# Attention mixing: the second kind of score goes into TensorE as fp32, its score matmuls move into another group's mixing, and the regrouping transfers change order

**Profile.** The page is one execution under the profiler, slowest core; times in us unless marked ns, Lnnn a source line. Parts: engine busy times, 40 slices in busy tenths (PEclk is TensorE's granted clock), DMA queues, the critical chain, the costliest instruction groups (busy, mean ns, idle before and its releaser), DMA issues. The chain is left out here.

```text
span 4457.0 us, 135391 instructions
## 1 busy us (share of the span) xinstructions
PE 3662.0 (82%) x47461; PEld 1917.8 (43%) x47461; DVE 3591.8 (81%) x7397; ACT 2742.7 (62%) x4675; POOL 3006.9 (67%) x2031
## 2 busy tenths in 40 slices
PE   7880388888888888888888888888888888849998
PEld 4550144434443443444444444444444444426665
DVE  5668389979987898899889888998899898936665
ACT  1220277767776776677667666776777667726665
POOL 1115277777777787777778877877778777825555
PEclk9895599999999999999999999999999999969999
DMA  3441487877887878788778878787888878737885
GB/s 97 120 121 21 108 182 179 183 189 179 182 184 183 182 179 191 173 181 183 183 183 185 181 178 187 178 184 181 187 183 184 193 175 183 177 113 185 193 198 136
DMA packets 430149, 753.46 MB, mean 169 GB/s; under 512 B 216071, under 2 KB 336824, under 8 KB 362568
## 3 DMA queue, kind: packets, MB, share of 16 engines
q1 hardware_dynamic: 395400, 713.07, 68.3%
q0 software_dynamic: 28608, 33.86, 4.0%
q10 hardware_dynamic: 6016, 5.08, 0.4%
HBM read 123.85 MB, written 94.18 MB: 49 GB/s over the span
## 5 line engine op out<-in xcount | busy, mean ns | idle before, releaser
L911 POOL TENSOR_TENSOR p_f_l<-p_by_query,p_f_h 128x1024 f16<-128x1024 f32 x1024 | 2166.3, 2137 | 661.6 <-DVE p_f_h L1140 650.4
L995 ACT COPY p_by_head<-p_ps_s 128x1024 f32<-128x1024 f32 x512 | 516.3, 1008 | 494.3 <-PE p_ps_s L1377 462.4
L1140 DVE CAST p_f_h<-p_by_query 128x1024 f16<-128x1024 f32 x1024 | 798.3, 820 | 24.9 <-DMA p_by_query<-p_by_head 24.9
L1377 PE MATMUL p_ps_s<-p_keys,p_q_s 96*32 96x512 f16 x8192 | 655.0, 397 | 198.2 <-ACT p_by_head L995 124.7
L1039 ACT ACTIVATE p_p<-p_ps_a,p_st 128x512 f32<-128x512 f32 x1024 | 700.6, 690 | 140.9 <-DVE p_st L1149 127.1
L1144 DVE TENSOR_REDUCE p_mx<-p_ps_a 128x1 f32<-128x512 f32 x1024 | 698.8, 682 | 25.8 <-PE p_ps_a L1397 11.5
L1192 DVE COPY p_pt<-p_ps_t 128x1024 f32<-128x1024 f32 x512 | 621.2, 1213 | 63.1 <-PE p_ps_t L1410 62.9
L1410 PE MATMUL p_ps_t<-p_ident,p_p 128*128 128x128 f32 x4096 | 585.1, 288 | 83.0 <-DVE p_q_s L1237 56.3
L1410 PEld LDWEIGHTS p_ps_t<-p_ident,p_p 128*128 128x128 f32 x4096 | 461.8, 146 | 322.0 <-issue 206.7
L1006 ACT ACTIVATE p_dd<-p_by_query 128x1024 f32<-128x1024 f32 x512 | 544.0, 1062 | 0.0
L1397 PE MATMUL p_ps_a<-p_dd,p_mixer 64*64 64x512 f32 x4096 | 533.9, 596 | 0.0
(11 more groups left out here) (212 smaller groups left out, 5436.1 us busy)
## 6 DMA issues: line engine op xcount, KB each, us to landing
p_by_query<-p_by_head SPq DMA_DIRECT2D x4096, 128.0 KB, 2.4
p_wt<-weights_d SPq DMA_DIRECT2D x78, 512.0 KB, 4.2
p_rows<-sorted_d SPq DMA_DIRECT2D x39, 520.0 KB, 6.8
p_q_s<-parts_d SPq DMA_DIRECT2D x384, 32.0 KB, 1.8
p_keys<-parts_d SPq DMA_DIRECT2D x24, 512.0 KB, 7.6
h_d<-p_hc SPq DMA_DIRECT2D x64, 128.0 KB, 1.7
v_d<-p_vs SPq DMA_DIRECT2D x64, 128.0 KB, 1.9
parts_d<-p_qt_hi SPq DMA_DIRECT2D x64, 128.0 KB, 2.4
```

The lines of the kernel that those rows point to most:

```text
L911: nc.gpsimd.tensor_tensor(f_l[:, k, kind], by_query[:, t, kind], f_h[:, k, kind], ALU.subtract).then_inc(fl_done.sem, 1)
L995: nc.scalar.copy(by_head[:, pb, hq, 0], ps_s[:]).then_inc(d_out.sem, 1)
L1140: nc.vector.tensor_copy(f_h[:, k, kind], by_query[:, t, kind]).then_inc(fh_done.sem, 1)
L1377: last_mm = pe.matmul(ps_s[i * HD:(i + 1) * HD, mh], q_s[:, g // 4, kind, g % 2 * 4 + i, g // 2 % 2 * HD:(g // 2 % 2 + 1) * HD], keys[:, g ...
```

**Old kernel.**

| what | value |
|---|---|
| time, median of 3 runs | 4484.33 us (4477.88 to 4487.42) |
| the profiled execution's own time | 4458.91 us |
| its span in the profile | 4457.0 us |
| TensorE matmul busy over the span | 3662.0 us (82%) |
| VectorE busy | 3591.8 us (81%) |
| ScalarE busy | 2742.7 us (62%) |
| GpSimd busy | 3006.9 us (67%) |
| GpSimd, `f_l` (1024 instructions) | 2166.3 us |
| VectorE, `f_h` (1024 instructions) | 798.3 us |
| regrouping transfers | 4096 of 128 KB, 2.4 us from issue to landing |

**Task.**

```python
dots = jnp.einsum('bhnd,bhmd->bhnm', q, k)
attn_eucl = dots * scale
attn_riem = dots ** 2 * riem_scale
attn_grass = jnp.einsum('bhnd,bhmd->bhnm', qgr, kgr) ** 2 * grassman_scale
a = jnp.concatenate([attn_eucl, attn_riem, attn_grass], axis=1)
...                                  # a scale and a shift per plane
a = jnp.einsum('oc,bcnm->bonm', conv_w, a) + conv_b[None, :, None, None]
a = jax.nn.softmax(a, axis=-1)
out = jnp.einsum('bhnm,bhmd->bhnd', a, v)
```

**Change tried.** The second kind (kind 1 of the scores, squared on ScalarE) is no longer cast and split: TensorE mixes it in one fp32 set straight from `by_query`, in place of three fp16 sets. VectorE casts and GpSimd subtracts the first kind alone. `mixed` waits for the transfer, not for `dd`, at its start; `dd` is waited for later. The kind 1 score matmuls of group g+4 now run inside the mixing of g, after its third set and ahead of the once-a-block work, where before those of g+5 ran at the end of group g. The eight transfers of a group go out in another order of (i, hq).

```diff
@@ -651,10 +651,10 @@
         pm = m.sb("pm", [3 * HD, H, HD], F16)
         by_head = m.sb("by_head", [P, 2, 2, 2, 2, 512])
         by_query = m.sb("by_query", [P, 4, 2, 2, 512])
-        f_h = m.sb("f_h", [P, 2, 2, 2, 512], F16)
-        f_l = m.sb("f_l", [P, 2, 2, 2, 512], F16)
-        mix_h = m.sb("mix_h", [P, 3, P // 2], F16)
-        mix_l = m.sb("mix_l", [P, 3, P // 2], F16)
+        f_h = m.sb("f_h", [P, 2, 2, 512], F16)
+        f_l = m.sb("f_l", [P, 2, 2, 512], F16)
+        mix_h = m.sb("mix_h", [P, P // 2], F16)
+        mix_l = m.sb("mix_l", [P, P // 2], F16)
         dd = m.sb("dd", [P, 2, 2, 512])
         hb = m.sb("hb", [P, 1, C])
         hx = m.sb("hx", [P, 1, C])
@@ -725,8 +725,8 @@
         g_out = m.count("g_out")
         turned_in = [m.count(f"turned_in{t}", 16 * H) for t in range(4)]
         dd_done = m.count("dd_done")
-        fh_done = m.count("fh_done", 2)
-        fl_done = m.count("fl_done", 2)
+        fh_done = m.count("fh_done")
+        fl_done = m.count("fl_done")
         h_in = m.count("h_in", 16)
         mix_gate = m.ctx.enter_context(nc.semaphore("p3_mix_gate"))
         mx_done = m.count("mx_done")
@@ -814,9 +814,8 @@
                 if free:
                     sp.wait_ge(mix_mm.sem, mix_mm.done(blk * NG + g - 4))
                     sp.sem_inc(pass_s, 1)
-                for i in range(4):
-                    for hq in range(2):
-                        sp.dma_start(by_query[hq * 4 + i::H, t], by_head[i * HD + slot:(i + 1) * HD:2, pb, hq]).then_inc(turned_in[t].sem, 16)
+                for i, hq in ((0, 0), (2, 1), (0, 1), (2, 0), (1, 0), (3, 1), (1, 1), (3, 0)):
+                    sp.dma_start(by_query[hq * 4 + i::H, t], by_head[i * HD + slot:(i + 1) * HD:2, pb, hq]).then_inc(turned_in[t].sem, 16)
 
             def work(b, nb, blk, follow, first=False, enter=False, last=False):
 
@@ -907,8 +906,7 @@
                 if second:
                     pool.wait_ge(mix_mm.sem, mix_mm.done(s - 2))
                 pool.wait_ge(fh_done.sem, fh_done.done(s))
-                for kind in range(2):
-                    nc.gpsimd.tensor_tensor(f_l[:, k, kind], by_query[:, t, kind], f_h[:, k, kind], ALU.subtract).then_inc(fl_done.sem, 1)
+                nc.gpsimd.tensor_tensor(f_l[:, k], by_query[:, t, 0], f_h[:, k], ALU.subtract).then_inc(fl_done.sem, 1)
 
             def spread_of(blk, after):
 
@@ -1120,8 +1118,8 @@
                 for kind in range(3):
                     link(nc.vector.tensor_tensor((mixer, shifter)[w][:, kind], cw[:, w, kind].unsqueeze(2).broadcast_to([P, H, OC]),
                                                  mask[:, 0].unsqueeze(1).broadcast_to([P, H, OC]), ALU.mult))
-            link(nc.vector.tensor_copy(mix_h[:], mixer[:].rearrange("p k o n -> p k (o n)")))
-            nc.vector.tensor_tensor(mix_l[:], mixer[:].rearrange("p k o n -> p k (o n)"), mix_h[:], ALU.subtract
+            link(nc.vector.tensor_copy(mix_h[:], mixer[:, 0].rearrange("p o n -> p (o n)")))
+            nc.vector.tensor_tensor(mix_l[:], mixer[:, 0].rearrange("p o n -> p (o n)"), mix_h[:], ALU.subtract
                                     ).then_inc(set_up.sem, 1)
             dve.wait_ge(shift_mm.sem, 1)
             link(nc.vector.tensor_tensor(const[:], ps_t[:, 0, 0:1], conv_b[:], ALU.add))
@@ -1136,8 +1134,7 @@
                 dve.wait_ge(turned_in[t].sem, turned_in[t].done(m))
                 if second:
                     dve.wait_ge(mix_mm.sem, mix_mm.done(s - 2))
-                for kind in range(2):
-                    nc.vector.tensor_copy(f_h[:, k, kind], by_query[:, t, kind]).then_inc(fh_done.sem, 1)
+                nc.vector.tensor_copy(f_h[:, k], by_query[:, t, 0]).then_inc(fh_done.sem, 1)
 
             def maximum(s, g, x):
                 dve.wait_ge(mix_mm.sem, mix_mm.done(s))
@@ -1378,24 +1375,25 @@
                                             keys[:, g % 2 * 4 + i, mh * 512:(mh + 1) * 512], start=True, stop=True)
                 last_mm.then_inc((d_mm, g_mm)[kind].sem, 1)
 
-            def mixed(s, g, second, between):
+            def mixed(s, g, m, second, between):
 
                 if second:
                     pe.wait_ge(p_done.sem, p_done.done(2 * s - 3))
-                pe.wait_ge(dd_done.sem, dd_done.done(s))
+                pe.wait_ge(turned_in[g % 4].sem, turned_in[g % 4].done(m))
                 pe.wait_ge(fh_done.sem, fh_done.done(s))
                 pe.sem_inc(mix_gate, 1)
-                high, low, k = f_h[:, g % 2], f_l[:, g % 2], g % 2
-                for n, (w, f) in enumerate(((mix_h[:, 0], high[:, 0]), (mix_l[:, 0], high[:, 0]), (mix_h[:, 2], high[:, 1]), (mix_l[:, 2], high[:, 1]),
-                                            (mixer[:, 1].rearrange("p o n -> p (o n)"), dd[:, k]), (mix_h[:, 0], low[:, 0]), (mix_h[:, 2], low[:, 1]))):
-                    if n == 5:
+                by_kind = mixer[:].rearrange("p k o n -> p k (o n)")
+                for n, (w, f) in enumerate(((mix_h, f_h[:, g % 2]), (mix_l, f_h[:, g % 2]), (by_kind[:, 2], by_query[:, g % 4, 1]),
+                                            (by_kind[:, 1], dd[:, g % 2]), (mix_h, f_l[:, g % 2]))):
+                    if n == 3:
                         between()
+                        pe.wait_ge(dd_done.sem, dd_done.done(s))
                         pe.wait_ge(fl_done.sem, fl_done.done(s))
                         pe.sem_inc(mix_gate, 1)
                     for x in range(2):
                         for mh in range(2):
                             last_mm = pe.matmul(ps_a[mh * 64:(mh + 1) * 64, g % 2, x], w[x * 64:(x + 1) * 64], f[x * 64:(x + 1) * 64, mh],
-                                                start=(n == 0), stop=(n == 6))
+                                                start=(n == 0), stop=(n == 4))
                 last_mm.then_inc(mix_mm.sem, 1)
 
             def transposed(s, g, second, held):
@@ -1467,9 +1465,12 @@
                 for g in range(NG):
                     s = blk * NG + g
                     ahead = None if last and g >= NG - 5 else (blk, g + 5) if g < NG - 5 else (blk + 1, g + 5 - NG)
+                    behind = None if last and g >= NG - 4 else (blk, g + 4) if g < NG - 4 else (blk + 1, g + 4 - NG)
                     s2 = s - 2 if g > 1 or not first else None
 
                     def between():
+                        if behind:
+                            scores(*behind, 1, False)
                         if g == 1 and not first:
                             weighted(blk - 1)
                         if g == 2 and not first:
@@ -1488,13 +1489,11 @@
                         held = (new_lo, 2 * blk + 2 + g - 3)
                     elif g in (1, 2, 5, 6, 7) and not first:
                         held = ({1: ot2_done, 2: delta_done, 5: xr_done, 6: logit_done, 7: picked_done}[g], blk - 1)
-                    mixed(s, g, g > 1 or not first, between)
+                    mixed(s, g, 2 * blk + g // 4, g > 1 or not first, between)
                     if ahead:
                         scores(*ahead, 0, False)
                     if g or not first:
                         transposed(s - 1, (g - 1) % NG, g > 1 or not first, held)
-                    if ahead:
-                        scores(*ahead, 1, False)
 
             made_ready(0, 0, 0, 1, None)
 
@@ -1502,7 +1501,8 @@
             made_ready(1, 1, 0, 0, None)
             for g in range(5):
                 scores(0, g, 0, g == 0)
-                scores(0, g, 1, False)
+                if g < 4:
+                    scores(0, g, 1, False)
             blocks(pe, body)
             transposed(NB * NG - 1, NG - 1, True, None)
             weighted(NB - 1)
```

**Estimate beforehand.** VectorE was taken as the old bound, TensorE as the new one at 5.92 us a group; with 0.35 us of waits, 6.27 us, so 0.37 x 512 = 190 us less: 4295 us, likely between 4190 and 4420.

**Effect.** Change in run time: -3.5%.

| | before | after |
|---|---|---|
| time, median | 4484.59 us (4477.88 to 4487.42) | 4325.40 us (4323.71 to 4334.55) |
| ratio, 95% interval | | 0.9651 (0.9634 to 0.9669) |
| span of the profiled execution | 4457.0 us | 4321.8 us |
| one group, mean in the attention | 2800 us / 422 = 6.64 us | 2700 us / 426 = 6.34 us |

The kernel became 159 us faster, 3.5%. The group lost 0.30 us, and 0.30 x 512 = 154 us, so nearly all of the gain lies in the attention's groups.

What follows compares the result with a forecast made beforehand.

Steps and rivals of the forecast that it cites:

- VectorE is the bound: Attention before the change: VectorE runs its casts back to back, 5.79 us of a 6.64 us group, so its order of work bounds.
- the subtraction is off the path: Attention: removing one of two GpSimd subtractions, 2.14 us a group, wins nothing, as GpSimd already waits 519 us for the casts.
- TensorE rises to 5.92 us a group and becomes the limit: Mixing: one fp32 set (0.86 us) for three fp16 sets (0.64) adds 0.22 us; TensorE then limits the group.
- The transfers still fit: Regrouping starts later, but a group's transfers take 4.93 us and fit in 6.27; the new order gets no gain.
- the 92 us that score matmuls wait for ScalarE's copies: Attention: moving kind 1 scores should take away some of this 92 us wait.
- 0.37 us of a possible 0.72: Attention group: at most 0.72 us can be won, of which 0.37 arrives, 190 us over 512 groups.
- the 0.35: TensorE's waits fill 0.94 us a group; an estimated 0.35 us of these stay after the change.

**Why the prediction came out right, and where its steps failed.**

The forecast was 190 us less and 159 us came; the direction and its main reason held, three of the steps did not, and their errors partly cancel.

**The main cause.** VectorE's order of work, with GpSimd behind it, set the old pace; taking the second cast and the second subtraction away freed it. With both put back as unread extra work, and TensorE's work left as the change has it, the kernel took 1.0206 of the old time instead of 0.9651. With that relief alone, without the moved score matmuls and the new transfer order, it took 0.9698. TensorE felt GpSimd through VectorE and not directly: in 2800 us of before its matmuls waited 210 us for VectorE, and those that read `f_l` were idle 0.4 us before them:

```profile
L1397 PE MATMUL p_ps_a<-p_f_l,p_mix_h 64*64 64x512 f16 x3384 | 268.9, 393 | 0.4
```

In 2700 us of after, the waits for VectorE are 86 us.

**"VectorE is the bound" was right, but "the subtraction is off the path" was wrong.** I priced VectorE's relief at the cast, 0.82 us a group, and gave nothing for GpSimd's subtraction because GpSimd waits 519 us for VectorE. An engine with idle time can still hold another one. VectorE's busy time fell by 1.46 us a group, not 0.82. Operations of 2 and 16 elements a partition took 1.74 and 1.76 us once a block and now take 0.16 and 0.18; they were held until a subtraction of GpSimd ended, 47 of 53 and 52 of 53 of them in the trace of before. The runs price it: the cast alone put back costs 0.5% (ratio 0.9703 against 0.9651), cast and subtraction together 5.5% (1.0206). So the subtraction, on top of the cast, is worth some 225 us. The subtraction without the cast was not run, so the two prices need not add; the cast alone may fall into time in which VectorE waits anyway.

The Trainium skill says in "SBUF — State Buffer", section "Who interferes with whom", that the two engines share a pair of ports under an exclusive lock, so that a VectorE instruction that needs the pair waits while GpSimd holds it. The held operations in the trace agree, as they end 0.02 to 0.05 us after GpSimd does.

**"TensorE rises to 5.92 us a group and becomes the limit" was wrong about the limit.** Its busy time rose from 5.70 to 0.911 x 6.34 = 5.78 us, 0.08 and not 0.22. That does not settle what the fp32 set costs: with VectorE's cast and GpSimd's subtraction put back, the very same matmuls are busy 5.96 us a group, 0.26 more than before, so the figure also moves with something other than the work. But with one mixing set less, TensorE's busy time fell from 911 to 880 us in 1000, yet the ratio stayed at 0.9638. It was not the limit.

**"The transfers still fit" was the step that hid the true limit.** I compared 4.93 us of one group's transfers with a group of 6.27 us and left it there. The queue that issues them has other transfers and waits for ScalarE's copies as well. Its waiting on semaphores fell from 206 us in 2800 to 87 us in 2700, and the copy that needs the buffers free began to wait for it (16 us before, 162 after). With one of the eight transfers left out, the time fell by another 2.4%, to 0.9412. So the chain of copy, transfer and freed buffer stopped the gain; whether the queue is full, the DMA engines are, or the chain is too long is open.

**The moved score matmuls helped a little, as said.** I had named the 92 us that score matmuls wait for ScalarE's copies. With the old place and the old transfer order they wait 148 us, with the new place 51, and the move brings 28 us (4338.84 against 4310.85 us, both with the old order). The new order of transfers does nothing that shows (0.9642 with the old one, 0.9651 with the new).

**Why the total was near.** I took 0.37 us of a possible 0.72 as won, for waits of TensorE that would stay: 5.92 us busy and 0.35 us waiting, 6.27 a group. What came is 5.78 busy and 0.56 waiting, 6.34. The relief of VectorE was larger than I said and the new limit was another one, and the 0.35 was a guess; that the total lies within 0.07 us of it is in part luck.

**What to carry to other kernels.**

When two engines take turns on the same data, look at the mean time of an engine's smallest operations. One that took 1.7 us for two elements here was held by the neighbour: it ended each time with the neighbour's instruction, and it was the neighbour's work that had to be cut. Before naming the next limit, ask of every shared queue how long it waits on semaphores, and not only how busy the engines are. If a work item is taken from a busy engine and the time stays the same, while that engine's waits grow by about as much, then the engine was not the limit.

**What the hardware did that I had not expected.**

- A VectorE cast of 2 elements a partition took 1.74 us on average with two GpSimd subtractions in a group, 0.16 us with one; where it began during a subtraction, it ended 24 to 28 ns after it.
- The same fp32 to fp16 cast of 128x1024 took 818 ns with two subtractions a group and 684 ns with one. With a second cast but one subtraction it stayed at 684.
- Removing 0.6 us of fp16 matmuls and adding an fp32 set that holds TensorE for 0.96 us raised TensorE's busy time by only 0.08 us a group, but by 0.26 us where VectorE and GpSimd had their old load back. What makes the same matmuls 5.78 us in one kernel and 5.96 in the other is not shown.
